# Zeros on TensorE ahead of the first matmul, halves of the embedding weights, one output tile in its own PSUM bank, and new orders

### Which function is being tuned?

```python
h = patches(x) @ W.T + b                      # (64, 64, 768) x (768, 256)
z = layernorm(h)
q, k, v = split(z @ W_qkv.T)                  # 16 heads of 64
dots = (q @ k.T) * 256 ** -0.5                # only the 6 largest of a row stay
h = h + (softmax(top6(dots)) @ relu(v)) @ W_out + b_out
z = layernorm(h)
for t in range(64):                           # z[t]: the 64 tokens of image t
    f = sigmoid(z[t] @ wf.T + c @ uf.T + bf)
    i = sigmoid(z[t] @ wi.T + c @ ui.T + bi)
    g = tanh(z[t] @ wc.T + c @ uc.T + bc)
    c = f * c + i * g
h = h + tanh(z @ wo.T + c @ uo.T + bo)        # the last c, in every time step
```

### Which lines change?

```diff
-DIRECT = 60
+DIRECT = 54
+WARMING = 28
-EARLY = 3
+EARLY = 5
...
-WEIGHTS = ("tok0", "tok1", "tok2", "v0", "v1", "q0", "q1", "k0", "k1", "out0", "out1", "ffn0", "ffn1", "rec0", "rec1")
+WEIGHTS = ("tok0", "tok1", "v0", "v1", "q0", "q1", "k0", "k1", "out0", "out1", "ffn0", "ffn1", "rec0", "rec1")
-LOADS = ("x0 x1 tok0 tok1 tok2 x2 x3 x4 tokb x5 v0 x6 v1 q0 q1 own0 x7 own1 own2 k0 own3 k1 small x8 out0 x9 own4 "
+LOADS = ("x0 tok0 tok1 x1 tokb x2 x3 x4 x5 v0 v1 q0 x6 own0 x7 q1 x8 x9 k0 k1 own1 out0 own2 own3 out1 own4 ffn0 own5 "
...
-OWN_BANK = (2, 3)
-LAST_TILES = (0, 1, 3, 2)
+OWN_BANK = (3,)
+LAST_TILES = (0, 1, 2, 3)
...
             if kind == "tok":
-                c = XC // 3
+                c = XC // 2
...
-                    if p == 0 and c % (XC // 3) == 0:
-                        pe.wait_ge(w_lo, weight_count(f"tok{c // (XC // 3)}"))
+                    if p == 0 and c % (XC // 2) == 0:
+                        pe.wait_ge(w_lo, weight_count(f"tok{c // (XC // 2)}"))
...
+            for n in range(WARMING):
+                blanks = pe.matmul(p_attn[:, 0:DIM], pd[:, 0, 0, 0, 0:P], pd[:, 0, 1, 0, :], start=True, stop=True)
+                if n == 0:
+                    blanks._wait_ge(blank_ok, 1)
             pe.wait_ge(ident_ok, 1)
...
-            dve.memset(pd[:].rearrange("p a b c d -> p (a b c d)").bitcast(F32), 0.0)
+            dve.memset(pd[:].rearrange("p a b c d -> p (a b c d)").bitcast(F32), 0.0).then_inc(blank_ok, 1)
```

```diff
 pe
-embed:3:2 embed:4:0 turn:0 embed:4:1 embed:4:2 embed:5:0 embed:5:1 embed:5:2 values:0:0 values:0:1 turn:1
-values:1:0 embed:6:0 embed:6:1 embed:6:2 query:0:0 query:0:1 embed:7:0 embed:7:1 embed:7:2 fold:0:0 embed:8:0
+embed:3:2 embed:4:0 embed:4:1 turn:0 embed:4:2 embed:5:0 embed:5:1 embed:5:2 values:0:0 embed:6:0 embed:6:1
+values:0:1 turn:1 embed:6:2 values:1:0 query:0:0 embed:7:0 embed:7:1 query:0:1 embed:7:2 values:1:1 fold:0:0
 act
-split:0 split:1 weight:0 weight:1 weight:2 split:2 split:3 split:4 weight:3 split:5 normal:0 weight:4
+split:0 weight:0 weight:1 split:1 split:2 split:3 split:4 split:5 weight:2 normal:0 weight:3 turn:0 split:6
 dve
-low:0 low:1 weight:0 weight:1 weight:2 low:2 embed:0 embed:1 spread:0 gather:0 spread:1 gather:1 embed:2
+low:0 weight:0 weight:1 low:1 low:2 embed:0 low:3 spread:0 embed:1 gather:0 spread:1 gather:1 low:4 embed:2
```

More of the change, by code:

```diff
@@ L440, in build_program @@
             sem(n) for n in ("warm_ok", "ident_made", "ident_ok", "power_ok", "zeroed"))
+        blank_ok = sem("blank_ok")
         bias_hi, bias_ok = sem("bias_hi"), sem("bias_ok")
```

### What does the profiler show before the change?

How to read it: one execution, slowest core, us unless ns; L and a number is a source line. 1 busy time by engine, 2 the same in 40 slices (tenths; PEclk the granted TensorE clock), 3 DMA queues, 4 the chain that set the end, 5 groups by cost and what they waited for, 6 DMA issues and landing times.

```text
span 319.4 us, 13700 instructions; the slowest of 8 cores (314.4 to 319.4 us)
## 1 busy us (share of the span) xinstructions
PE 293.2 (92%) x5576; PEld 228.8 (72%) x5576; DVE 242.7 (76%) x859; ACT 186.3 (58%) x425; POOL 145.6 (46%) x291
## 2 busy tenths in 40 slices
PE   0879979999999999999999999999999999998775
PEld 0666857678776786777797878787777688767663
DVE  5567859998897759787467977989877778988434
ACT  4558694798757754657655558647554563452102
POOL 0189874689544624748724638434233322200000
PEclk9999979999999999999999999999999999997556
DMA  6999954531212021122103100000000000000001
GB/s 176 265 317 280 266 187 125 165 98 49 59 30 80 3 53 47 57 55 59 53 5 105 54 7 5 6 4 4 5 2 6 4 2 5 2 4 3 4 2 66
DMA packets 8722, 21.73 MB, mean 68 GB/s; under 512 B 1490, under 2 KB 2642, under 8 KB 8660
## 3 DMA queue, kind: packets, MB, share of 16 engines
q1 hardware_dynamic: 8516, 20.73, 21.9%
q10 hardware_dynamic: 144, 0.13, 0.1%
HBM read 19.80 MB, written 0.52 MB: 64 GB/s over the span
## 4 chain that ended last, share of the span: by engine, by line
PE 70%; DVE 13%; SPq 6%; DMA 5%; issue 3%; ACT 3%; POOL 0%; DVEq 0%; ACTq 0%
PE p_v L600 7%; PE p_v L604 6%; PE p_v L603 6%; DMA xf<-in_x 5%; PE p_gates L812 5%; PE p_embed L600 5%; PE p_embed L604 4%; PE p_embed L603 4%; PE p_gates L830 4%; PE p_wide L671 3%; PE p_attn L719 3%; SPq L513 3%; PE p_wide L600 2%; PE p_wide L604 2%; PE p_wide L603 2%
## 5 line engine op out<-in xcount | busy, mean ns | idle before, releaser
L536 POOL TENSOR_TENSOR xs_lo<-xf,xs_hi 128x256 f16<-128x256 f32 x87 | 64.6, 760 | 25.8 <-ACT xs_hi L904 25.7
L600 PE MATMUL p_embed<-tokw_hi,xs_hi 128*128 128x256 f16 x168 | 47.2, 281 | 10.0 <-DVE tokw_lo L1016 9.4
L600 PE MATMUL p_v<-vw_hi,zt_hi 128*128 128x512 f16 x128 | 48.6, 379 | 0.5 <-DVE vn_lo L1016 0.4
L604 PE MATMUL p_v<-vw_hi,zt_lo 128*128 128x512 f16 x128 | 48.5, 379 | 0.0
L603 PE MATMUL p_v<-vw_lo,zt_hi 128*128 128x512 f16 x128 | 48.5, 379 | 0.0
L922 ACT ACTIVATE vn_hi<-p_v 128x512 f16<-128x512 f32 x64 | 37.8, 595 | 16.7 <-PE p_v L604 16.3
L603 PE MATMUL p_embed<-tokw_lo,xs_hi 128*128 128x256 f16 x168 | 47.1, 280 | 0.0
L604 PE MATMUL p_embed<-tokw_hi,xs_lo 128*128 128x256 f16 x168 | 47.0, 280 | 0.0
L1016 DVE SCALAR_TENSOR_TENSOR vn_lo<-p_v,vn_hi 128x512 f16<-128x512 f32 x64 | 43.5, 682 | 3.2 <-ACT vn_hi L922 2.9
L991 ACT ACTIVATE gt<-pre 128x48 f32<-128x48 f32 x60 | 14.5, 242 | 43.2 <-DVE pre L1155 43.1
L904 ACT ACTIVATE xs_hi<-xf 128x768 f16<-128x768 f32 x32 | 26.8, 839 | 9.2 <-DMA xf<-in_x 4.9
(11 more groups left out here) (192 smaller groups left out, 987.0 us busy)
## 6 DMA issues: line engine op xcount, KB each, us to landing
xf<-in_x SPq DMA_DIRECT2D x32, 384.0 KB, 3.4
stage<-in_v_w SPq DMA_DIRECT2D x2, 512.0 KB, 9.0
stage<-in_q_w SPq DMA_DIRECT2D x2, 512.0 KB, 9.1
hown<-h SPq DMA_DIRECT2D x64, 8.0 KB
stage<-in_k_w SPq DMA_DIRECT2D x2, 512.0 KB, 7.7
stage<-in_out_w SPq DMA_DIRECT2D x2, 512.0 KB, 7.5
stage<-in_ffn_w SPq DMA_DIRECT2D x2, 512.0 KB, 9.8
stage<-in_rec_w SPq DMA_DIRECT2D x2, 512.0 KB, 4.0
```

The lines of the kernel that those rows point to most:

```text
L536: low = pool.tensor_tensor(xs[1][:, p % XS, cut], xf[:, p % XB, cut], xs[0][:, p % XS, cut], ALU.subtract)
L600: first = pe.matmul(o, sh, mh, start=start, stop=False, skip_group_check=skip)
L604: return pe.matmul(o, sl, mh, start=False, stop=stop, skip_group_check=skip)
```

### How fast was the old version?

| what | us |
|---|---|
| time, median of 3 runs (lowest, highest) | 321.67 (320.29, 322.0) |
| the profiled execution's own time | 320.96 |
| its span on the slowest core, core 7 (the other cores: 314.4 to 319.1) | 319.4 |
| PE busy, 5576 matmuls | 293.2 (92%) |
| DVE, ACT, POOL busy | 242.7, 186.3, 145.6 |
| PE busy in 0 to 8, 8 to 16, 16 to 24, 24 to 32 us | 0.00, 6.55, 6.08, 7.24 |
| PE busy in 32 to 48, 48 to 64 us | 13.53, 15.59 |
| PE busy in 64 to 100, 100 to 150, 150 to 200, 200 to 250 us | 35.95, 49.78, 49.77, 50.00 |
| PE busy in 250 to 280, 280 to 300, 300 to 310, 310 to 320 us | 29.20, 16.97, 7.37, 5.14 |
| share of the 16 DMA engines in 8 to 16, 16 to 24, 24 to 32, 32 to 48 us | 1.02, 0.97, 0.95, 0.73 |

### Did it help?

The kernel now needs 1.0% less time.

The changed kernel took 317.75 us in the median of 5 runs (317.4 to 318.64), and the kernel before 321.67 us in the same session. The ratio is 0.9897, 95% interval 0.9869 to 0.9925. In a later session, beside the kernel before on one chip, it was 316.7 us against 320.59 us, ratio 0.988 (0.9841 to 0.9919). So the change makes the kernel faster by 1.0 to 1.2%. Runs in which one die was disturbed are left out of all ratios and of all means over runs.

What follows compares the result with a forecast made beforehand. TensorE was taken to bound the kernel from about 50 to 290 us; start 1.5, gaps 2 and tail 0.6 us summed to 4.1 us, giving 317.5 us, range 312.5 to 322.5.

Steps and rivals of the forecast that it cites:

- The start: First embedding: fast pace gives back about 1.8 us, beginning earlier about 1.2 us; 1.5 of these 3 us counted.
- The gaps: TensorE idle at 20 and 42 us, then clock at 0.50: new list fills part, 2 of about 5 us.
- TensorE busy from 50 to 290 us: TensorE bounds the kernel there and its real work stays the same, so time can come only from outside.
- The tail: Serial end: state products for one own bank save 1.3 us, VectorE has one more sum; 0.6 us counted.
- Six direct steps: In the tail: six more steps trade a VectorE sum against twelve matmuls, worth nothing at the low clock.
- The way to the other side: x10 to x12 behind ffn weights: starved stretch at clock 0.50, 4 us more than won, 325.5 us; slower 0.13.

### Why was the prediction right in total and wrong in its parts?

The prediction gave 317.5 us; 317.75 us was measured. It reached that as 1.5 us from the start, 2 us from gaps in the first 48 us, and 0.6 us from the tail. Undoing the change in steps gives another split. Each kernel was timed against the kernel before on its own chip; the last column is the mean end of the 8 cores, over all runs, less that of the kernel before (give or take 0.2 to 0.4 us):

| what of the change is in | ratio of the times (95% interval) | mean end, us |
|---|---|---|
| nothing | 1 | 0 |
| all up to the first step of the recurrence (95 us) | 0.9972 (0.9938 to 1.0005) | -0.5 |
| all up to step 53 | 0.993 (0.9908 to 0.9951) | -2.1 |
| all (0.9897 in the first session) | 0.988 (0.9841 to 0.9919) | -2.9 |
| only what lies behind step 53 | 0.9957 (0.992 to 0.9994) | -0.8 |

The main cause of the 1.0 to 1.2% is therefore the new order of the engines' lists behind the first 95 us, together with the direct form that it needs in steps 54 and 55. In the mean of the cores the orders between 95 us and step 53 are worth 1.6 of 2.9 us, the last steps (their order, the direct form of steps 54 to 59, the bank) 0.8 us, and the first 95 us with zeros, weight halves, low halves and transfers 0.5 us. In the time of the slowest core the three shares are 0.4%, 0.3 to 0.5% and 0.3%, too close for their intervals to rank them; that time gained more (3.9 us) because the slowest core also moved 1.1 us nearer to the mean. The rows come from different chips, and a difference between chips would go into the step from one row to the next.

- **The start: 1.8 us from the fast pace, 1.2 us from an earlier beginning, 1.5 us of these 3 counted.** The first embedding did begin earlier, by 1.39 us on core 7 and by 1.0 to 1.4 us in the mean of the cores. The fast pace gave back little: pair 0 took 3.2 to 3.5 us in the mean in place of 3.7 us, because half of it now waited for the second half of the weights (1.68 us on core 7). And the lead did not last. The first step that needs normalised rows came at 21.7 us before and at 21.8 us and 21.9 us in the two profiles after. Counting each matmul's columns at 2.4 GHz (26.5 ns at least), the mean core had done 7.5 us of work at 20 us before and 8.7 us after; at 32 us 16.9 and 16.5 (float32 matmuls counted as the others). At 95 us it was 73.9 us before and, with the new start alone, 74.6 us, so a little of it came back, by what is not known. The zeros alone gave a ratio of 0.9997 when they were added to the kernel before (321.08 us), and without them the changed kernel took 318.02 us: nothing either way. In the kernel before they were over well ahead of the weights (by 2.2 us on core 0), and the granted clock fell back to 0.50 on six of the eight cores.
- **The gaps: of the waits at 20 and 42 us and the half clock behind the second, 2 us come back.** This term failed. The wait at 42 us on core 7 went, but the one at 20 us grew (PE busy for 0.24 of 2 us in place of 0.68), and the granted clock of 0.50 moved behind it: 23.0 to 26.4 us in place of 43.8 to 47.3 us. Only cores 4 and 7 of the profile before had that low clock between 16 and 280 us; two cores had it in each profile after, for 3.4 to 6.9 us. So a row of the slowest core was taken for all of them, and no less of it was left. (The gaps and the slow clock that the prediction names add up to 4.4 us, where it says about 5.) Start and gaps, forecast at 3.5 us, measured 0.5 us in the mean of the cores and 0.9 us by the ratio, whose interval reaches to nothing.
- **TensorE busy from 50 to 290 us "almost without a gap", so nothing to win there.** This step failed, and with it the largest share was missed. New orders between 95 us and step 53 were worth 1.6 us of the mean end and 0.4% of the time. With the new start and the old orders behind it, PE of the mean core was idle for 1.91 us between 95 us and step 54; with the new orders up to step 53, for 1.15 us. That accounts for 0.8 us; the rest of the share is not accounted for.
- **The tail, 0.6 us: one product for the bank less, one sum on VectorE more.** The size is near, the way is another. From PE's end of the last step to the end of the span it took 8.0 us before and 7.8 us after, as `outx:3`, the 1.5 us of products for the last output tile, moved there, and VectorE's seven instructions follow. What that move gave is in the recurrence, which the prediction does not mention: `outx:3` had stood between steps 61 and 62, and from update to update they took 2.45 us before and 1.86 us after.
- **Six direct steps, "nothing at the low clock".** True of the steps from 56 on by themselves, about 1.86 us in both forms (2.08 us where the gates of the last group stand on PE between two direct steps). It missed steps 54 and 55, where VectorE also makes the rows of the last groups. There the new order and the direct form belong together, worth 0.2 to 0.4 us from update 53 to update 58. With all of the last steps' change on the kernel before it measured 320.52 us (ratio 0.9957); with the direct form alone 321.66 us against 320.2 us (1.0034, slower); and the changed kernel with the sums put back 320.64 us, ratio 0.9978, as each sum stood behind work that waits for GpSimd.
- **The way to the other side**, a second starved stretch with half the clock and 4 us lost, did not come: the half clock of the changed kernel is the one that moved from 43.8 to 23.0 us. It did come in the mixture of the old start with the new later orders, where PE was starved at the seam of the lists (ratio 1.0004).

That the sum was right is luck: by the ratios, 2.6 us too much for the start and the gaps stood against 1.3 us for the middle that had no term and 0.5 to 1 us too little for the last steps.

What stays open is which of the moved steps between 95 us and step 53 bring that share, and which part of the start brings its 0.3%; neither was taken apart.

### What carries over to other kernels?

- Earlier work at the start of a kernel is worth only what is left of it at the first wait that it does not shorten (here 1.4 us at 8 us, nothing at 22 us). Compare work done at several times in both traces before you count it.
- A form of a step that costs the same by itself can still decide what order is possible. Ask which other instructions of an in-order engine stand between its producer and its consumer, and test the order and the form together as well as apart.
- One core's gap is not eight cores' gap: read the same stretch on all cores before it goes into a sum. A gap that is gone in one place can stand in another, with the low clock behind it. And when lists are spliced for an experiment, look at the seam first.

### What did the hardware show that was not expected?

The granted clock had a third level. The windows of core 2 of the changed kernel in its first session:

```profile
22.00:36.00 14.00, 13.21 (x99) 8.76 (x99) 9.44 (x16) 9.99 (x15) 7.08 (x11) 0.81 1.00 314
37.00:40.00 3.00, 3.00 (x70) 2.04 (x68) 2.40 (x8) 3.00 (x5) 2.57 (x6) 1.00 0.51 174
41.00:55.00 14.00, 14.00 (x167) 9.97 (x166) 11.46 (x32) 9.46 (x19) 9.75 (x18) 0.81 0.81 220
```

At 0.81, 512 columns took 0.26 us from start to start, against 0.21 to 0.22 us at 1.00. It came in pairs of cores at nearly the same time (in this profile 2 and 3, 4 and 5, 6 and 7), for 3 to 21 us at a stretch and only in the first 62 us, with the zeros and without, in the new order and the old. It was in none of the five profiles of the two later sessions, which ran on other chips, nor in the first profile of the kernel before. The Trainium skill ("TensorE: Matmul & The Clock Gate", section "Seeing it yourself") names a peak-current limit that takes the clock of a die to 13/16, which is 0.8125. The level agrees with these traces. That it takes the whole die and holds as long as dense work lasts does not, as it came and went by pairs of cores, and the same cores ran at 1.00 from 62 us to 290 us with PE busy throughout.

The kernel before took 321.63, 320.2 and 320.59 us in three sessions on three chips, a difference of 0.4% and so not small beside 1%. Whether the stretches at 0.81 make it is not shown. Only ratios and differences within a session stand in the table of shares above.
